# A decoder layer on eight cores: values of the retention in two rounded parts, context values feature by feature, a split query product, and another order

## The diff under test

The value weight, once centred, is split into a high and a low part, and the values are the sum of three fp32r products with tokens in the rows; they are copied to their padded place in four pieces in place of two. The context values are computed with features in the rows, both blocks side by side, copied out and turned by two transposes. Block 0's cross queries begin with the high part of the input and are handed on in two halves; the transposes ahead of them write another bank. Block 1's context values, keys and retention values, the signs and sizes of the feed-forward weights, and several steps of the norms stand elsewhere in the engines' orders.

```diff
+        qx_bank = [[banks[0][0][:, 0, :], banks[0][1][:, 1, :]], [row_bank[:, 0, :], row_bank[:, 1, :]]]
+
+        x1T_bank = [big[:, 3, :, :], row_bank]
...
             def values(n, half):
 
+                done(eng, "xTl", n)
                 if n == 1:
-                    landed(eng, "xT1_in")
                     done(eng, "q_terms", n)
-                eng.wait_ge(S["wv"], 1)
-                o = banks[n][1].rearrange("p t c -> p (t c)")
-                for seq in (2 * half, 2 * half + 1):
-                    for kc in range(KC):
-                        for par in range(2):
-                            mm = eng.matmul(o[par * SEQ:(par + 1) * SEQ, seq * P:(seq + 1) * P],
-                                            xT_in[n][:, kc, seq * SEQ:(seq + 1) * SEQ], w_values[:, kc, par, :],
-                                            start=(kc == 0), stop=(kc == KC - 1), tile_position=(0, par * SEQ))
+                eng.wait_ge(S["wv_lo"], 1)
+                toks = slice(half * P, (half + 1) * P)
+                mm = split_product(banks[n][1][:, half, :],
+                                   [(a[n][:, kc, toks], w[:, WV, kc, :])
+                                    for a, w in ((T_lo, w_hi), (T_hi, w_lo), (T_hi, w_hi)) for kc in range(KC)])
                 if half == 1:
                     mm.then_inc(S["v"], 1)
...
             def ctx_values():
 
                 landed(eng, "kv_in")
+                landed(eng, "c0_in")
+                landed(eng, "c1_in")
                 tile_done(eng, "rm", 1, 1)
-                for n in range(NB):
-                    landed(eng, f"c{n}_in")
-                    for t in range(TP):
-                        toks = slice(t * P, (t + 1) * P)
-                        at = (n * TP + t) * XG * XD
-                        mm = split_product(value_bank[:, at:at + XG * XD],
-                                           [(cT_in[n][:, kc, toks], kv_raw[:, 1, kc, :]) for kc in range(KC)])
+                for kc in range(KC):
+                    for n in range(NB):
+                        mm = eng.matmul(value_bank[n * SEQ:(n + 1) * SEQ, :], kv_raw[:, 1, kc, :], cT_in[n][:, kc, :],
+                                        start=(kc == 0), stop=(kc == KC - 1), tile_position=(0, n * SEQ))
+                mm.then_inc(S["vt_ps"], 1)
+
+            def ctx_value_rows():
+
+                landed(eng, "ident_in")
+                eng.wait_ge(S["vt_sb"], 1)
+                for t in range(TP):
+                    mm = eng.transpose(value_bank[:, t * P:(t + 1) * P], vx_t[:, t * P:(t + 1) * P], ident[:, :])
                 mm.then_inc(S["vx_ps"], 1)
...
                 landed(eng, "ident_in")
                 if n == 1:
                     eng.wait_ge(S["w_thr"], 1)
-                transposes(x1[n], banks[n][0], "x1T", n, "x1d")
+                else:
+                    tile_done(eng, "rm", 1, 1)
+                transposes(x1[n], x1T_bank[n], "x1T", n, "x1d")
 
             def cross_queries(n):
-                done(eng, "x1Tl", n)
+                done(eng, "x1Th" if n == 0 else "x1Tl", n)
                 eng.wait_ge(S["w_late"], 2)
-                project(WXQ, T_hi[n], T_lo[n], banks[0][1] if n == 0 else row_bank, "xq")
+                o = qx_bank[n]
+
+                def part(oc, low, first=False, last=False):
+                    cols = slice(oc * P, (oc + 1) * P)
+                    for kc in range(KC):
+                        for w in ((w_hi,) if low else (w_hi, w_lo)):
+                            mm = eng.matmul(o[oc], w[:, WXQ, kc, cols], (T_lo if low else T_hi)[n][:, kc, :],
+                                            start=(first and kc == 0 and w is w_hi), stop=(last and kc == KC - 1))
+                    return mm
+
+                part(0, False, first=True)
+                if n == 0:
+                    part(1, False, first=True)
+                    done(eng, "x1Tl", n)
+                    part(0, True, last=True).then_inc(S["xq_first"], 1)
+                    part(1, True, last=True).then_inc(S["xq"], 1)
+                else:
+                    part(0, True, last=True)
+                    part(1, False, first=True)
+                    part(1, True, last=True).then_inc(S["xq"], 1)
 
             def cross_scores(n, t):
 
                 i = TP * n + t
-                done(eng, "qx", n)
+                if i == 0:
+                    eng.wait_ge(S["qx_first"], 1)
+                else:
+                    done(eng, "qx", n)
                 done(eng, "kx_sb", n)
                 if i == 0:
                     done(eng, "vx_sb", 0)
                 else:
                     eng.wait_ge(S["xd"], 2 * i)
                 for c in range(KC):
+                    if i == 0 and c == 1:
+                        done(eng, "qx", 0)
...
             ctx_keys(0)
             ret_out(0)
             ret_values(1, 0)
+            ctx_values()
             ret_values(1, 1)
-            ctx_values()
+            ctx_value_rows()
             x1_transposes(0)
             variances(1)
-            ctx_keys(1)
             cross_queries(0)
             cross_scores(0, 0)
+            ctx_keys(1)
             ret_out(1)
             shift_transposes(0, 0, 0)
             shift_transposes(0, 0, 1)
...
 
-            def value_weight():
-
+            def value_weight_high():
                 eng.wait_ge(S["vc"], 1)
-                src = big[:, 2, :, :].rearrange("p k (h a d) -> p k h a d", a=2, d=HD)
-                for par in range(2):
-                    mm = copy(w_values[:, :, par, :].rearrange("p k (h d) -> p k h d", d=HD), src[:, :, :, par, :])
-                mm.then_inc(S["wv"], 1)
+                copy(w_hi[:, WV, :, :], big[:, 2, :, :]).then_inc(S["wv_hi"], 1)
...
-                for par in range(2):
-                    rows = slice(par * SEQ, (par + 1) * SEQ)
-                    o = v_pad[n][rows, :, :].rearrange("p s (h a d) -> p (s h) a d", a=2, d=HD)[:, :, par, :]
-                    mm = copy(o, banks[n][1][rows, :, :].rearrange("p t (h d) -> p (t h) d", d=HD))
+                for b in range(2):
+                    src = banks[n][1][b * SEQ:(b + 1) * SEQ, :, :].rearrange("p t (h a d) -> p t h a d", a=2, d=HD)
+                    for par in range(2):
+                        o = v_pad[n][par * SEQ:(par + 1) * SEQ, :, :]\
+                            .rearrange("p (t b) (h a d) -> p t b h a d", b=2, a=2, d=HD)
+                        mm = copy(o[:, :, b, :, par, :], src[:, :, :, par, :])
                 mm.then_inc(S["v_par"], 1)
...
             def cross_values():
                 done(eng, "vx_ps", 0)
-                copy(vx[:, :], value_bank).then_inc(S["vx_sb"], 1)
+                copy(vx[:, :].rearrange("p (n t d) -> p t n d", n=NB, t=TP),
+                     value_bank.rearrange("p (t n d) -> p t n d", t=TP, n=NB)).then_inc(S["vx_sb"], 1)
+
+            def feature_values():
+                eng.wait_ge(S["vt_ps"], 1)
+                copy(vx_t[:, :], value_bank).then_inc(S["vt_sb"], 1)
...
+            def first_cross_queries(c):
+                eng.wait_ge(S[("xq_first", "xq")[c]], 1)
+                copy(qx[0][:, c, :], qx_bank[0][c]).then_inc(S[("qx_first", "qx")[c]], 1)
+
             def cross_queries(n):
                 done(eng, "xq", n)
-                o = banks[0][1] if n == 0 else row_bank
-                copy(qx[n][:, :, :], o[:, :, :]).then_inc(S["qx"], 1)
+                copy(qx[n][:, :, :], row_bank[:, :, :]).then_inc(S["qx"], 1)
...
             input_high("xT", 1)
             key_query_high(WK)
             gate_weight_high()
-            value_weight()
             input_high("cT", 0)
+            value_weight_high()
+            cross_query_high()
             key_parities(0)
             value_parities(0)
-            key_parities(1)
-            cross_query_high()
+            cross_key_high()
+            input_high("cT", 1)
             gate_tanh(0)
             gate_tanh(1)
             eng.preload_act_table_set("natural_log_exp_and_others")
             squares(0)
-            cross_key_high()
-            input_high("cT", 1)
+            key_parities(1)
             head_logs(0)
             head_rstd(0)
-            weight_signs(0)
             value_parities(1)
             cross_keys(0, 0)
             cross_keys(0, 1)
+            weight_signs(0)
+            feature_values()
             norm_rstd(0, 1)
             squares(1)
             high_part("x1T", 0)
+            cross_values()
             head_logs(1)
-            cross_values()
             head_rstd(1)
-            cross_queries(0)
+            first_cross_queries(0)
+            first_cross_queries(1)
+            weight_sizes(0)
             cross_keys(1, 0)
+            cross_values_spread(0)
+            cross_values_spread(1)
             cross_keys(1, 1)
-            cross_values_spread(0)
-            weight_sizes(0)
+            weight_signs(1)
             exponent(0, 0, 0)
             exponent(0, 0, 1)
```

(76 more changed lines are left out.)

## The program it belongs to

```python
# retention
V = jnp.einsum('bsh,nhd->bnsd', X, W_V)
ret = jnp.einsum('bnsd,bntd->bnst', Q, K) * D[None]      # Q, K rotated
Y = jnp.einsum('bnst,bntv->bnsv', ret, V)
...
Yn = ((Yg - mu) / jnp.sqrt(var + EPS)) * gn_weight + gn_bias
return gate * Yn @ W_O
# cross attention; k = v = ctx_2048
qh = (q @ Wq.T);  kh = (k @ Wk.T);  vh = (v @ Wv.T)
attn = jax.nn.softmax(score / math.sqrt(HEAD_DIM), axis=-1)
out = jnp.einsum('bhqk,bhkd->bhqd', attn, vh) @ Wfc.T + bfc
# feed-forward
h = jax.nn.gelu(x @ w1_q.T + b1, approximate=False)
out = h @ w2_q.T + b2
# the layer
x = _layernorm(x + retention(x))
x = _layernorm(x + cross(x, ctx_2048))
x = _layernorm(x + ffn(x))
```

## The kernel as it stood

| | |
|---|---|
| time, median of 3 runs | 97.64 us (96.96 to 99.24) |
| the profiled execution's own time | 97.5 us |
| span of its slowest core (of all cores) | 95.7 us (93.7 to 95.7) |
| TensorE busy | 78.8 us, 82% |
| VectorE busy | 72.9 us, 76% |
| ScalarE busy | 57.9 us, 60% |
| GpSimd busy | 24.7 us, 26% |

### One profiled run, no edit

One profiled execution on the slowest core, in us unless ns is written; L12 is line 12 of the kernel. 1 busy time (PEld: TensorE's weight loads), 2 busy tenths in 40 slices (PEclk: granted clock), 3 DMA queues, 4 the chain that ended last, 5 costly groups with the idle time before them and its releaser, 6 DMA issues.

```text
span 95.7 us, 2507 instructions; the slowest of 8 cores (93.7 to 95.7 us)
## 1 busy us (share of the span) xinstructions
PE 78.8 (82%) x1016; PEld 66.3 (69%) x1016; DVE 72.9 (76%) x129; ACT 57.9 (60%) x110; POOL 24.7 (26%) x34
## 2 busy tenths in 40 slices
PE   0199999995798999792997969999699997999910
PEld 0179898994567797661775847877469985999900
DVE  3035999998057975569989999999746997779780
ACT  3254245479279956647988577743939992279240
POOL 7100016504379945000000000000092136500400
PEclk9999999999999999999999999999999999999999
DMA  0989999999400000220000000000000000000033
GB/s 6 285 179 284 300 340 286 270 321 326 140 8 0 7 0 3 55 65 0 0 0 7 0 0 0 7 0 0 0 7 0 0 0 0 0 7 0 0 110 110
DMA packets 5226, 7.47 MB, mean 78 GB/s; under 512 B 1248, under 2 KB 3424, under 8 KB 4960
## 3 DMA queue, kind: packets, MB, share of 16 engines
q1 hardware_dynamic: 4928, 7.06, 25.1%
q10 hardware_dynamic: 288, 0.26, 0.8%
HBM read 6.53 MB, written 0.52 MB: 74 GB/s over the span
## 4 chain that ended last, share of the span: by engine, by line
PE 33%; DVE 29%; DMA 10%; issue 10%; ACT 9%; SPq 3%; POOLq 1%; POOL 1%; ACTq 0%
DVE heads_a L1031 7%; DMA xpos<-in_c_xpos 7%; PE pair L289 6%; PE big L276 5%; PE pair L330 4%; DVE e_max L1020 4%; PE pair L428 4%; DMA vx_by_row<-vx 4%; SPq L221 3%; DVE w1q L1049 2%; PE pair L370 2%; PE pair L271 2%; PE pair L385 2%; PE big L357 2%; PE pair L556 2%
## 5 line engine op out<-in xcount | busy, mean ns | idle before, releaser
L1219 POOL TENSOR_TENSOR x<-x_in,b_sb 128x256 f32<-128x256 f32 x4 | 3.2, 812 | 32.9 <-DVE x_in L1011 32.9
L478 PE MATMUL pair<-ident,heads_a 128*128 128x128 f32 x64 | 8.7, 278 | 2.3 <-issue 1.8
L1020 DVE TENSOR_REDUCE e_max<-big 128x16 f32<-128x1024 f32 x8 | 9.4, 1217 | 1.2 <-PE big L460 1.2
L478 PEld LDWEIGHTS pair<-ident,heads_a 128*128 128x128 f32 x64 | 7.0, 142 | 4.5 <-issue 4.5
L767 ACT ACTIVATE heads_b<-pair 128x512 f32<-128x512 f32 x16 | 8.8, 589 | 1.8 <-PE pair L478 1.8
L1031 DVE TENSOR_TENSOR heads_a<-big,e_max 128x1024 f32<-128x1024 f32 x8 | 9.4, 1210 | 0.0
L556 PE MATMUL pair<-w2q,w_lo 128*128 128x256 f32 x32 | 8.2, 294 | 0.1
L556 PE MATMUL pair<-w2q,w_hi 128*128 128x256 f32 x32 | 7.9, 282 | 0.0
L299 PE MATMUL big<-xT_in,heads_a 128*128 128x256 f32 x8 | 3.8, 650 | 4.4 <-DMA heads_a<-in_wkq 4.4
L276 PE MATMUL big<-T_lo,w1q 128*128 128x256 f32 x32 | 6.7, 292 | 0.0
L556 PEld LDWEIGHTS pair<-w2q,w_lo 128*128 128x128 f32 x32 | 6.1, 190 | 0.5 <-issue 0.3
(11 more groups left out here) (138 smaller groups left out, 214.4 us busy)
## 6 DMA issues: line engine op xcount, KB each, us to landing
w_raw<-in_w SPq DMA_DIRECT2D x2, 1024.0 KB, 11.5
cT_in<-in_ct SPq DMA_DIRECT2D x2, 256.0 KB, 6.3
x_in<-in_x SPq DMA_DIRECT2D x2, 256.0 KB, 10.0
out<-x_b SPq DMA_DIRECT2D x4, 128.0 KB, 1.7
heads_a<-in_wkq ACTq DMA_DIRECT2D x2, 128.0 KB, 3.8
xT_in<-in_xt SPq DMA_DIRECT2D x2, 128.0 KB, 3.6
heads_a<-in_wkq SPq DMA_DIRECT2D x1, 256.0 KB, 4.7
xT_in<-in_xt SPq DMA_DIRECT2D x1, 256.0 KB, 6.0
```

What stands on the lines that cost most here:

```text
L478: mm = eng.transpose(turn_bank[r % 2][:, q // 2, q % 2 * P:(q % 2 + 1) * P], flat[:, (4 * r + q) * P:(4 * r + q + 1) * P], ident[:, :])
L1020: eng.tensor_reduce(e_max[n][:, heads], score_rows(half), AX.X, ALU.max).then_inc(S["xm"], 1)
```

## A guess before measuring

No single engine was taken to bound the kernel where the change acts; from 41.5 us VectorE's softmax sets the pace. 97.6 - 0.4 - 0.2 - 0.2 - 0.4 = 96.4 us, range 94.9 to 98.1 us (8 in 10).

## Measured

Run time went down by 0.76%.

The changed kernel takes 96.51 us (96.05 to 103.72, 20 runs) and the kernel before 97.53 us (96.49 to 99.24, 20 runs). The ratio is 0.9924, with a 95% interval of 0.9898 to 0.9950; a second time, beside two of the experiments, it was 0.9899 (0.9860 to 0.9937). So the change gives 0.7 to 1.0 us. Other executions of the changed kernel take a few microseconds more, with the cores of one die on a lower granted clock; the ratios leave those out.

A forecast was written before the change was run, and what follows sets the result against it.

The forecast's parts named there:

- The first maximum 1.2 us earlier: Ahead of the softmax: without the second context keys and with the query product begun early, the maximum starts about 1.2 us earlier.
- The signs take that gain up; what comes through is some 0.4 us: On ScalarE: the second weight's signs, 1.90 us, precede the first exponentials; only 0.4 us comes through, from the context values' spread.
- values in rounded parts: On TensorE: a block's values shrink from 1.97 us to about 1.4 us, with little of it on the path.
- The retention ends where it did: Block 0: values start over 1 us later, but a 1.71 us TensorE hole in block 1's values hides it.
- The prediction's other side: Later decays not hidden: 1.2 us on VectorE, with signs and sizes on ScalarE, reach the end, 98.6 us; no own chance.
- The signs leaving the stretch at 50 us, 0.2 us: On ScalarE: the second weight's signs no longer stand in the stretch at 50 us, worth perhaps 0.2 us.
- Pairing the norm's steps, 0.2 us: In the norms: pairing their steps saves about 0.2 us.
- the earlier power for block 0's last norm, 0.4 us: Near the end: this power, 1.11 us on the chain, is asked for earlier, gaining 0.4 us until the last product holds the end.

## Review

### Why the prediction was right, and in which steps it was not

The time, 96.5 us against 96.4 forecast, and the direction came out. The sum did not come about as written. The distances below are differences of median starts over the eight cores of one execution.

**The main cause.** The gain is the lead of the first softmax maximum. Block 0's query product begins on the high part of the input while VectorE still makes the low part (a subtraction behind the first layer norm), and its halves are handed on singly. From block 0's low part to the first maximum it is 3.18 us instead of 4.34, and from the maximum to the last record 52.51 us in both kernels. With the query product whole again the kernel took 97.50 us (ratio to before 1.0000) and had 4.35 us; with the split product alone on the kernel before it took 96.81 us (0.9953). With the context values computed feature by feature added to that it reached 0.9856 (0.9809 to 0.9903), the level of the whole change.

**The first maximum 1.2 us earlier: right.** It came 1.29 us earlier. The prediction gave part of this to block 1's context keys, which no longer stand ahead of the product. With the keys moved and the product whole the distance was 4.35 us, so moving the keys alone gave nothing. No run has the split product with the keys still ahead of it.

**"The signs take that gain up; what comes through is some 0.4 us": the step that failed.** ScalarE makes the signs of the feed-forward's second weight ahead of the first exponentials, and these did start only 0.42 us earlier (44.62 to 44.20 us). But nothing on VectorE waits for them at once. Behind the first shifts VectorE has 1.8 us of block 1's norm to do. It next needs the root of the variance, which stands behind two exponentials on ScalarE. It waited 0.36 us for it in every core of the changed kernel, and 0.36 us too with the signs moved behind the exponentials: that wait is the root itself, which ScalarE makes from VectorE's last result, and not the row ahead of it. So the low part of block 1 came 1.40 us earlier, not 0.4. With the signs moved out of the way the exponentials started 0.9 us sooner behind the maximum and the low part not at all (9.66 against 9.67 us). In the kernel before the wait was 0.36 to 0.39 us in seven of the eight cores, so the spread of the context values, which split the exponentials there and was the prediction's source for the 0.4 us, held nothing back in them either. The mechanism is real elsewhere: with plain values in the changed kernel a transfer of the context values landed late, the same row of ScalarE started 0.8 us later, and the kernel took 97.24 us (0.9975) where the changed one took 96.59. The step mistook a row that was just in time, by some 0.05 us, for one that was late.

**A term that the prediction does not have.** It put the values in rounded parts at nothing in the time. Up to the first maximum that holds, but behind it the changed kernel is 0.7 us slower without them. All eight cores then have a packet of instructions between 37.5 and 39.5 us, among the transfers of the context values, and one of these lands after 3.2 to 3.8 us instead of 2.0; with the rounded values the packet lies outside them. If the packet is what delays the transfer, the lead comes through whole in the changed kernel only because the packet lies elsewhere, which the prediction did not consider: that is luck.

**The retention ends where it did: right, by another cover.** The later values and rotations do not show: with plain values and a mended order block 0's low part came at 35.65 us, changed at 35.72. The prediction let a 1.71 us hole in TensorE cover them. Six of the eight cores had no hole in before. The time comes back between the start of block 0's retention values and their squares: 2.46 us changed and 2.92 before. It takes both parts of the change. With rounded values alone it is 2.96 us, with plain values and the other orders 2.92. Among these orders the later key sum of block 1 is the likely one, though no run moved it alone. The rounded values alone made the kernel slower, 97.81 us (1.0090). The prediction's other side, the later decays not being hidden, had 1.0 us together with the signs and sizes; the traces show 0.4 of the 0.9 us.

**The signs leaving the stretch at 50 us, 0.2 us: nothing.** From block 1's low part to the sum of block 0's second norm it is 13.97 us in both.

**Pairing the norm's steps, 0.2 us, and the earlier power for block 0's last norm, 0.4 us: a loss and a smaller gain.** The power is GpSimd's step that turns a variance into the factor of the norm. The last sum of VectorE stood 0.29 us behind TensorE's end and stands 0.04 behind it, so the earlier power gave 0.25 us. The power of block 1's second norm came 0.68 us sooner behind its sum. But the normalising steps took 1.54 us instead of 0.74 beside GpSimd's moved sum, and up to TensorE's end the stage is 15.83 us after 15.48. As a whole it is 18.33 us after 18.22. With all tail orders put back the kernel took 96.45 us (0.9861, interval 0.9805 to 0.9917). The prediction summed single waits of a chain whose next link, TensorE's transposes and products, it had not followed.

An underestimate of about 1 us in front and an overestimate of 0.9 us behind cancelled: that the sum came out so close is luck. The gain of about 1.3 us in the traces is 0.7 to 1.0 us in the timed ratios, where 1.2 us were forecast, so part of the close hit lies in the kernel before, which measured 97.53 us in 20 runs and not the 97.64 us the sum began from.

What stays open: that the packet of instructions delays the context's transfer rests on its time and the landing agreeing in every core looked at, and not on a run that moves the packet alone. Why it comes at least 5 us later with the rounded values was not tried; their TensorE program is shorter, so the same block of it may be asked for later.

### What to carry to other kernels

A product of parts need not wait for its last part: order it so that what is ready first is multiplied first, and hand on each half as it is done. When a lead is born, ask which later wait is the last to end, not which engine looks full: a row that starts late costs nothing while its first reader has work of its own. Moved orders come in pairs across engines; putting one of a pair back (the signs and sizes without the mean that reads them) left TensorE idle for 2.67 us, and an order made for one part (the query weight's rounding) turned harmful when that part was taken out.

### What the runs showed of the hardware that was not expected

In the profile, packets of instructions take a share of the same 16 transfer engines as data. One of 0.02 MB had 1.2% of them over 9 us, which makes an estimated 1.7 us of one engine, and in that core one of four 64 KB transfers landed in 3.8 us instead of 2.0. In every core whose packet fell among these transfers, one landing was of 2.7 to 4.2 us (36 cores in five kernels, the one before among them, packets from 37.5 to 42 us); in the cores with the packet elsewhere, no landing was over 2.7 us. The Trainium skill, "Runtime: NRT & Kernel Launch", section "Instruction fetch mechanics", has each sequencer fetch its program in blocks of 16 KiB by a transfer queue of its own, mostly hidden; the packets' size agrees (8 of them are 0.13 MB), and here a data transfer beside one landed late.

A normalising step of 128x256 on VectorE took 0.81 us beside a sum of 128x256 on GpSimd and 0.41 us without one; the sum took 0.73 us either way.
